# One block on one core: the output projection of an attention group moved behind the first pair of score units of the next group

## Chip, cores and metric

The kernel runs on one core of a Trainium2 chip. The metric is the device time of one execution in microseconds (us). A core has five engines that run apart and meet only at semaphores: TensorE (PE), VectorE (DVE), ScalarE (ACT), GpSimd (POOL) and SyncE (SP, which here issues transfers).

## The reference, cut to what matters

2048 tokens (8 rows of 256, six classes) are embedded by convolutions and a layer norm to vectors of 192. Then an attention part and an expert part follow, each behind a layer norm and each added to the residual. The change lies in the attention part. Its heart is:

```python
q = feature_map(x @ Wq); k = feature_map(x @ Wk); v = x @ Wv   # elu + 1, 4 heads of 64
...
S = S + k_i v_i^T;  z = z + k_i                                # running sums over a row
out_i = (q_i S) / max(q_i z, 1e-6)
...
h = h + (out @ Wo) * sigmoid(x @ Wg)
```

Because the running sums cover the tokens up to i, this is causal attention with scores q.k and no softmax: the scores of a row of 256 tokens, masked below the diagonal, times the values with a column of ones beside them, give numerator and denominator.

## The kernel before, in words

**Tiling.** The 2048 tokens are 16 tiles of 128; four tiles are a group (`GROUPS` is 4), so a group has 512 tokens, two rows. `attention(g, before, more)` is written once for each engine. It runs for g = 0, then in a hardware loop for g = 1 and 2, then for g = 3 (`before` is false for group 0, `more` is false for group 3). After group 3 come router, shared expert and the routed experts, from about 128 us to the end.

**A software pipeline by hand.** Each engine's `attention(g)` holds work of three groups: that of group g itself; the tail of group g - 1 (denominators, reciprocals, division, output projection, gate, residual, third layer norm); and the head of group g + 1 (embedding, two layer norms, transposes to `xt`). There is no scheduler. Every engine executes its own list in the order in which it is written, and one waiting instruction holds up all behind it.

**TensorE, L1247.** In a group: `keys_queries(g, 0)` (L1159), `denominators(g - 1)` (L1132), `keys_queries(g, 1)`, `embed(g + 1)` (L1085), `spread(g - 1)` (L1140: transposes of the reciprocals `recB` into banks 4 and 5), `values_gates(g)` (L1169: four tiles of values and gates, alternately in banks 2 and 3), `output(g - 1)` (L1179: the projection of `oT` with `wo`; tiles 0 and 1 into bank 2, tiles 2 and 3 into bank 3), then eight score units. `scores(g, n)` (L1110) makes units n and n + 1 into banks 4 and 5; `weighted(g, n)` (L1121) multiplies the masked scores of unit n with the values. Ahead of the last weighted units stand `transposes(g + 1)` (L1093, L1096), which turn the normed embedding `xn` of the next group into banks 0 and 1.

**The waits around the change.** `output` waits for the four divisions of `divide(g - 1)` (`s_nrm`, L754), and for ScalarE's evictions of values and gates: tile 2 to free bank 2, tile 3 to free bank 3 (`s_vg`). The first `scores` waits for `s_phi` alone; that banks 4 and 5 are free of what `spread` put there follows before the change from the fact that `output`, ahead of it, has waited for the divisions, which read them. `scores(g, 2)` waits until ScalarE has copied units 0 and 1 out of banks 4 and 5 into `sT` (`s_ev`, L542).

**VectorE, L802.** In a group it makes the features `kphi` and `qphi` (L734), the reciprocals `den`, `rec`, `recB` (L741 to L747), the second pair of features, the divisions (L754), the first statistics of group g + 1, and then, in this order:

```python
if before:
    gated(g - 1, (0, 1))          # L763, waits for the first half of output (s_wo)
if more:
    scaled_by_gamma(g + 1)        # L706
if before:
    gated(g - 1, (2, 3))          # L763, waits for the second half
if more:
    embedding_norm(g + 1)         # L712
    statistics(1, g + 1, ...)     # L693 to L698
    normed(g + 1)                 # L721: xn, for which transposes(g + 1) wait
```

After them come `residual(g - 1)` (L771), `low(g + 1)` (L726, L728) and the third statistics of group g - 1. In group 3 the part for g + 1 falls away.

**ScalarE, L569.** Features, embedding copies, values and gates (L525, L528), then the copies of the scores with, between them, the high parts of expert weights (L566), the numerators (L561) and, in `high(g + 1)`, the copies of the transposes to `xt` (L507, L509). In group 3 two of the L566 copies stand between the gates and the first score copy.

**GpSimd, L412.** In groups 1 to 3 it begins with three `low_chunk` (L409, subtractions over 128 x 768 between two SBUF tensors), then `rsqrt` and masks (L402). What releases it to them is `rsqrt(2, g - 1)` at the end of its part of the group before, which waits for VectorE's third statistics.

Of the kernel before, what the change touches and what calls it, by code (L numbers as in the profile page):

```python
# [49 lines left out]
def tower(nc, windows, classes, conv_w, tok_mask, gamma, beta, w_qk, w_vg, w_o, ident_in, w_gu, w_dn, w_sdn,  # L50
# [5 lines left out]
    with ctx:  # L56
# [3 lines left out]
        def sem(name):  # L60
            return ctx.enter_context(nc.semaphore(name))
# [164 lines left out]
        s_nrm = sem("s_nrm")  # L226
# [853 lines left out]
        def _(pe):  # L1080
            def embed(g):
                pe.wait_ge(s_oh, g + 1)
                wait(pe, s_lo, 2 * g)
                for t in range(GT):
                    mm = pe.matmul(bank[t // 2][:, (t % 2) * D:(t % 2 + 1) * D], onehot[:, t * P:(t + 1) * P],  # L1085
                                   cwr[:, :], start=True, stop=True)
                    if t % 2:
                        mm.then_inc(s_conv, 1)

            def transposes(g):  # L1090
                pe.wait_ge(s_xn, GT * g + GT)
                for t in range(GT):
                    mm = pe.transpose(bank[0][:, t * P:(t + 1) * P], xn[:, t, 0:P], ident[:, :])  # L1093
                mm.then_inc(s_T, 1)
                for t in range(GT):
                    mm = pe.transpose(bank[1][0:D1, t * P:(t + 1) * P], xn[:, t, P:D], ident[:, :])  # L1096
                mm.then_inc(s_T, 1)

            def scores(g, n):

                pair, b = n // 4, n // 2 % 2
                if n >= 2:
                    pe.wait_ge(s_ev, 8 * g + n)
                if n % 4 == 0:
                    pe.wait_ge(s_phi, 4 * g + (2 if n == 0 else 4))
                for kt in range(2):
                    o = b * S + kt * P
                    for odd in range(2):
                        r = slice(odd * HD, odd * HD + HD)
                        mm = pe.matmul(bank[4 + odd][:, kt * S:kt * S + S - kt * P], kphi[r, pair, o:o + P],  # L1110
                                       qphi[r, pair, o:b * S + S], start=True, stop=True)
                        if kt:
                            mm.then_inc(s_sc, 1)

            def weighted(g, n):
                hd, b = 2 * (n // 4) + n % 2, n // 2 % 2
                if b == 0:
                    wait(pe, s_nd, 4 * g + hd - 1)
                pe.wait_ge(s_mask, 8 * g + n + 1)
                for kt in range(2):  # L1120
                    mm = pe.matmul(bank[6 + hd % 2][:, b * S + kt * P:b * S + S], vp[:, 2 * b + kt, hd, :],  # L1121
                                   sT[:, n % 4, kt * S:kt * S + S - kt * P], start=kt == 0, stop=kt == 1)
                mm.then_inc(s_pv, 1)

            def denominators(g):

                for hd in range(HEADS):
                    wait_apart(pe, s_nd, 4 * g + hd + 1)
                    r = HD if hd % 2 == 0 else 0
                    for t in range(GT):  # L1130
                        c = 384 + 2 * t + hd // 2
                        mm = pe.transpose(bank[4 + hd % 2][:, c:c + 1], numden[r:r + 1, hd, t * P:(t + 1) * P],  # L1132
                                          ident[r:r + 1, r:r + 1])
                mm.then_inc(s_denT, 1)

            def spread(g):
                pe.wait_ge(s_recB, g + 1)
                for pair in range(2):
                    for t in range(GT):
                        mm = pe.transpose(bank[4 + pair][:, t * P:(t + 1) * P],  # L1140
                                          recB[:, t, 2 * pair:2 * pair + 2, :].rearrange("p h c -> p (h c)"),
                                          ident[:, :])
                    mm.then_inc(s_recT, 1)

            def keys_queries(g, pair):


                if pair == 0:
                    pe.wait_ge(s_hi, 2 * g + 1)
                for m in (2 * pair, 2 * pair + 1):  # L1150
                    if m < 2:
                        wait(pe, s_vg, 12 * g - 3 + 3 * m)
                    else:
                        pe.wait_ge(s_act, 8 * g + 2 * m - 2)

                    for k, (x, w) in enumerate(pieces(xt, wqk, slice(m * P, (m + 1) * P), slice(0, GN))):
                        if m == 0 and k in (2, 3):
                            pe.wait_ge(s_lo, 2 * g + k - 1)
                        mm = pe.matmul(bank[2 + m % 2][:, :], w, x, start=k == 0, stop=k == 4)  # L1159
                    mm.then_inc(s_proj, 1)  # L1160

            def values_gates(g):
                for t in range(GT):
                    if t < 2:
                        pe.wait_ge(s_act, 8 * g + 6 + 2 * t)
                    else:
                        pe.wait_ge(s_vg, 12 * g + 3 * t - 3)
                    for k, (x, w) in enumerate(pieces(xt, wvg, slice(0, 448), slice(t * P, (t + 1) * P))):
                        mm = pe.matmul(bank[2 + t % 2][:, 0:448], x, w, start=k == 0, stop=k == 4)  # L1169
                    mm.then_inc(s_proj, 1)  # L1170

            def output(g, last):
                pe.wait_ge(s_nrm, 4 * g + 4)
                for t in range(GT):
                    if t % 2 == 0 and not last:

                        pe.wait_ge(s_vg, 12 * (g + 1) + (9, 12)[t // 2])
                    for k in range(2):
                        mm = pe.matmul(bank[2 + t // 2][:, (t % 2) * D:(t % 2 + 1) * D], oT[:, k, t * P:(t + 1) * P],  # L1179
                                       wo[:, k, :], start=k == 0, stop=k == 1)  # L1180
                    if t % 2:
                        mm.then_inc(s_wo, 1)

            def transposes3(g):
                pe.wait_ge(s_x3, GT * g + GT)
                wait(pe, s_lo3, 2 * g)
                for t in range(GT):
                    mm = pe.transpose(bank[0][:, t * P:(t + 1) * P], x3[:, g * GT + t, 0:P], ident[:, :])
                mm.then_inc(s_T3, 1)
                for t in range(GT):  # L1190
                    mm = pe.transpose(bank[1][0:D1, t * P:(t + 1) * P], x3[:, g * GT + t, P:D], ident[:, :])
                mm.then_inc(s_T3, 1)
# [54 lines left out]
            def attention(g, before, more):  # L1247
                keys_queries(g, 0)
                if before:
                    denominators(g - 1)  # L1250
                keys_queries(g, 1)
                if more:
                    embed(g + 1)
                if before:
                    spread(g - 1)
                values_gates(g)
                if before:
                    output(g - 1, False)
                for n in range(0, 8, 2):
                    scores(g, n)  # L1260
                    if n == 6 and more:
                        transposes(g + 1)
                    if n in (2, 6) and not more:
                        transposes3(n // 4)
                    if n >= 2:
                        if n == 2:
                            pe.wait_ge(s_vg, 12 * g + 12)
                        weighted(g, n - 2)
                        weighted(g, n - 1)
                weighted(g, 6)  # L1270
                weighted(g, 7)
# [17 lines left out]
            pe.wait_ge(s_wlo, 2)  # L1289
            pe.wait_ge(s_const, 4)  # L1290
            attention(0, False, True)
            with pe.Fori(1, GROUPS - 1) as g:
                attention(g, True, True)
            attention(GROUPS - 1, True, False)


# [199 lines left out]
```

## Time and profile before

| | us |
|---|---|
| median of 3 runs | 336.48 (333.54 to 338.31) |
| the profiled execution, its own time | 335.99 |
| its span in the trace | 334.2 |

The span runs from the first to the last recorded instruction; 1.8 us lie around it. In the rows, a line begins with start and duration in us; "xN" merges N instructions of one form, and the bracket at the end is the idle time of the engine before them, with what released it. A matmul record's duration includes its way through the array, so the chain of the work that ended last, which is cut from one release to the next, is the better source for the time a step takes on TensorE. "PEclk" is the granted TensorE clock as a share of 2.4 GHz; 0.50 is the lower level of 1.2 GHz.

### The profile page before, as it was taken

The numbers are of one execution on the slowest core, as the hardware profiler recorded it, in microseconds if no ns is written. First come the engines' busy times: TensorE is split into PE (matmuls) and PEld (weight loads), VectorE is DVE, ScalarE is ACT, GpSimd is POOL, SyncE is SP. The second block draws the span as 40 slices with busy tenths as digits, with TensorE's granted clock in tenths as the row PEclk, the third lists the DMA queues.
The fourth block names the chain that finished last, engine by engine and source line by source line (L and its number), as shares of the span: only waits on it lengthen the run. The fifth ranks groups of instructions, "written<-read, shape, count | busy, mean of one in ns | idle before, by whom it ended". The sixth has DMA issues, their size and how long they took to land.

```text
span 334.2 us, 5780 instructions
## 1 busy us (share of the span) xinstructions
PE 285.7 (86%) x1702; PEld 251.8 (75%) x1703; DVE 196.7 (59%) x526; ACT 150.4 (45%) x355; POOL 135.9 (41%) x149
## 2 busy tenths in 40 slices
PE   1668998987897999999599999498799799899990
PEld 1646887867785887777488988398798799898890
DVE  2756669789678865776846232054555556552485
ACT  3238875754574576138012022025465565554240
POOL 0701551472339262011457777101533543545142
PEclk9999999995998999999699999789999999999996
DMA  6999150013003105000112222311422422211692
GB/s 180 237 214 210 37 166 1 3 47 94 0 0 97 47 2 208 5 2 0 48 49 71 79 76 82 97 36 37 130 81 75 116 84 83 85 49 60 183 320 89
DMA packets 25164, 29.07 MB, mean 87 GB/s; under 512 B 3175, under 2 KB 21178, under 8 KB 25142
## 3 DMA queue, kind: packets, MB, share of 16 engines
q1 hardware_dynamic: 21624, 21.72, 24.9%
q0 software_dynamic: 3408, 7.00, 6.1%
q8 instruction: 12, 0.20, 0.2%
q10 hardware_dynamic: 110, 0.08, 0.1%
q14 instruction: 10, 0.08, 0.1%
HBM read 16.36 MB, written 12.42 MB: 86 GB/s over the span
## 4 chain that ended last, share of the span: by engine, by line
PE 58%; DVE 13%; issue 9%; POOL 7%; DMA 6%; ACT 3%; SPq 2%; DVEq 0%; POOLq 0%; ACTq 0%
PE bank L1359 11%; PE bank L1225 8%; PE bank L1377 7%; PE bank L1169 4%; POOL sorted_x L462 4%; PE bank L1121 4%; PE bank L1159 3%; PE bank L1179 3%; PE bank L1243 3%; DMA wgu<-routed 3%; PE bank L1110 2%; POOL rstd L396 2%; PE bank L1140 2%; PE bank L1198 1%; PE bank L1347 1%
## 5 line engine op out<-in xcount | busy, mean ns | idle before, releaser
L471 POOL DMA_INDIRECT routed<-ys,dest x39 | 37.9, 972 | 61.9 <-ACT ys L651 31.5
L1225 PE MATMUL bank<-x3t,wgu 128*128 128x512 f32 x240 | 59.9, 406 | 0.0
L1225 PEld LDWEIGHTS bank<-x3t,wgu 128*128 128x128 f32 x240 | 45.7, 193 | 10.3
L606 ACT ACTIVATE sg<-bank 128x512 f32<-128x512 f32 x24 | 14.3, 598 | 63.0 <-PE bank L1225 62.9
L396 POOL TENSOR_TENSOR rstd<-var_eps,half_neg 128x4 f32<-128x4 f32 (+1 forms) x12 | 13.1, 1088 | 63.0 <-DVE var_eps L698 62.9
L462 POOL DMA_INDIRECT sorted_x<-x,pos x32 | 31.7, 992 | 16.2 <-issue 15.9
L1243 PE MATMUL bank<-wsdn,hid 128*128 128x192 f32 x192 | 34.6, 340 | 0.0
L799 DVE TENSOR_TENSOR hid<-bank,sg 128x512 f32<-128x512 f32 x24 | 16.5, 689 | 30.1 <-ACT sg L606 26.2
L1243 PEld LDWEIGHTS bank<-wsdn,hid 128*128 128x128 f32 x192 | 33.6, 201 | 0.5
L1028 DVE TENSOR_TENSOR hs<-bank,sgs 128x192 f32<-128x192 f32 x39 | 13.9, 357 | 25.4 <-ACT sgs L644 24.8
L409 POOL TENSOR_TENSOR wgu<-stage,wgu 128x768 f32 (+1 forms) x12 | 23.9, 2006 | 6.6 <-ACT wgu L566 6.6
L1359 PE MATMUL bank<-wgu,xst_odd 128*128 x90 | 18.8, 349 | 7.3 <-issue 7.3
L1377 PEld LDWEIGHTS bank<-wdn,hsT 128*128 128x128 f32 x195 | 24.4, 191 | 0.2
L1377 PE MATMUL bank<-wdn,hsT 128*128 x195 | 24.5, 277 | 0.0
L1121 PE MATMUL bank<-sT,vp 128*128 128x128 f32 (+1 forms) x128 | 23.6, 333 | 0.0
L1121 PEld LDWEIGHTS bank<-sT,vp 128*128 128x128 f32 x128 | 20.2, 191 | 2.5
L644 ACT ACTIVATE sgs<-bank 128x192 f32<-128x192 f32 x39 | 12.9, 331 | 20.4 <-PE bank L1359 19.9
L1359 PEld LDWEIGHTS bank<-wgu,xst_odd 128*128 128x128 f32 x90 | 15.2, 188 | 8.8 <-issue 8.8
L1359 PE MATMUL bank<-wgu,xst_even 128*128 x105 | 21.8, 349 | 0.0
L1159 PE MATMUL bank<-xt,wqk 128*128 128x512 f32 x80 | 20.9, 404 | 0.7 <-ACT xt L507 0.3
L402 POOL TENSOR_SCALAR_AFFINE_SELECT sT<-sT 128x256 f32<-128x256 f32 x32 | 13.4, 436 | 18.4 <-ACT sT L542 18.4
L1169 PE MATMUL bank<-wvg,xt 128*128 128x448 f32 x80 | 20.4, 415 | 0.5 <-ACT gt L528 0.5
(156 smaller groups left out, 535.8 us busy)
## 6 DMA issues: line engine op xcount, KB each, us to landing
stage<-w_gu_dram SPq DMA_DIRECT2D x12, 384.0 KB, 3.2
sorted_x<-zero SPq DMA_DIRECT2D x1, 3763.5 KB, 24.8
xs<-sorted_x SPq DMA_DIRECT2D x39, 96.5 KB, 2.2
wgu<-routed SPq DMA_DIRECT2D x8, 384.0 KB, 6.6
stage<-w_dn_dram SPq DMA_DIRECT2D x4, 384.0 KB, 4.7
out_dram<-h SPq DMA_DIRECT2D x16, 96.0 KB, 2.1
ids<-windows_dram SPq DMA_DIRECT2D x4, 198.0 KB
routed<-ys,dest POOLq DMA_INDIRECT x39
```

The lines of the kernel that those rows point to most:

```text
L396: pool.tensor_tensor(out, var, half_neg[:, :], ALU.pow).then_inc(s_rs[k], 1)
L409: pool.tensor_tensor(wgu[:, 1::2, at], stage[:, j, :, :], wgu[:, 0::2, at].bitcast(F32), ALU.subtract).then_inc(s_glo, 1)
L462: pool.indirect_dma_start(out=sorted_x, out_offset=bass.IndirectOffsetOnAxis(ap=pos[:, k, t:t + 1].bitcast(U32), axis=0), in_=x3[:, t, :], ...
L471: pool.indirect_dma_start(out=routed, out_offset=bass.IndirectOffsetOnAxis(ap=dest[:, odd, j:j + 1].bitcast(U32), axis=0), in_=ys[:, odd, ...
L799: dve.tensor_tensor(hid[:, m, :], bank[3 + 2 * (m % 2)][:, :], sg[:, m % 2, :], ALU.mult).then_inc(s_hid, 1)
L1121: mm = pe.matmul(bank[6 + hd % 2][:, b * S + kt * P:b * S + S], vp[:, 2 * b + kt, hd, :], sT[:, n % 4, kt * S:kt * S + S - kt * P], start= ...
L1159: mm = pe.matmul(bank[2 + m % 2][:, :], w, x, start=k == 0, stop=k == 4)
L1169: mm = pe.matmul(bank[2 + t % 2][:, 0:448], x, w, start=k == 0, stop=k == 4)
L1225: mm = pe.matmul(bank[2 + 2 * (m % 2) + k][:, :], w, x, start=n == 0, stop=n == 4)
L1243: mm = pe.matmul(shared_at(g, t), hid[:, m, t * P:(t + 1) * P], wsdn[:, m, :], start=m == 0, stop=m == HTILES - 1)
L1359: mm = pe.matmul(bank[2 + j][:, 0:CHUNK], x, w, start=n == 0, stop=n == 4)
L1377: mm = pe.matmul(down_bank(j, not more), x, w, start=n == 0, stop=n == 4)
```

## The change

The output projection of group g - 1 now follows the first pair of score units of group g. Since those scores write banks 4 and 5 and no longer have `output` and its wait ahead of them, the wait for the divisions is put ahead of them by itself.

```diff
                 values_gates(g)
                 if before:
-                    output(g - 1, False)
+                    pe.wait_ge(s_nrm, 4 * g)
                 for n in range(0, 8, 2):
                     scores(g, n)
+                    if before and n == 0:
+                        output(g - 1, False)
                     if n == 6 and more:
                         transposes(g + 1)
```

TensorE in the loop over groups 1 and 2, before: from the fourth tile of values and gates (L1169) through the output projection (L1179, two halves) to the first score units (L1110) and the second (the one that waits for `s_ev`).

```order
L1169 MATMUL bank<-wvg,xt 128x448 [waits s_vg]
L1169 MATMUL bank<-wvg,xt 128x448 x4
L1177 REGISTER_ALU [waits s_nrm]
L1179 MATMUL bank<-wo,oT 128x192 [waits s_vg]
L1179 MATMUL bank<-wo,oT 128x192 x3
L1177 REGISTER_ALU
L1179 MATMUL bank<-wo,oT 128x192 [waits s_vg]
L1179 MATMUL bank<-wo,oT 128x192 x3
L1105 ISA
L1110 MATMUL bank<-qphi,kphi 128x256 [waits s_phi]
L1110 MATMUL bank<-qphi,kphi 128x256
L1110 MATMUL bank<-qphi,kphi 128x128 x2
```

The same place after the change, from the fourth tile's last matmuls on.

```order
L1169 MATMUL bank<-wvg,xt 128x448 x4
L1258 REGISTER_ALU
L1105 REGISTER_ALU [waits s_nrm]
L1110 MATMUL bank<-qphi,kphi 128x256 [waits s_phi]
L1110 MATMUL bank<-qphi,kphi 128x256
L1110 MATMUL bank<-qphi,kphi 128x128 x2
L1177 REGISTER_ALU [waits s_nrm]
L1179 MATMUL bank<-wo,oT 128x192 [waits s_vg]
L1179 MATMUL bank<-wo,oT 128x192 x3
L1177 REGISTER_ALU
L1179 MATMUL bank<-wo,oT 128x192 [waits s_vg]
L1179 MATMUL bank<-wo,oT 128x192 x3
```

The four score matmuls have passed the eight of the output projection; the wait for the divisions stands ahead of both. In group 3, behind the loop, the same move, from the difference of the two lists:

```order
 L1169 MATMUL bank<-wvg,xt 128x448 x4
+L1110 MATMUL bank<-qphi,kphi 128x256 [waits s_phi,s_nrm]
+L1110 MATMUL bank<-qphi,kphi 128x256
+L1110 MATMUL bank<-qphi,kphi 128x128 x2
 L1179 MATMUL bank<-wo,oT 128x192 [waits s_vg,s_nrm]
 L1179 MATMUL bank<-wo,oT 128x192 x3
 L1179 MATMUL bank<-wo,oT 128x192 [waits s_vg]
 L1179 MATMUL bank<-wo,oT 128x192 x3
-L1110 MATMUL bank<-qphi,kphi 128x256 [waits s_phi]
-L1110 MATMUL bank<-qphi,kphi 128x256
-L1110 MATMUL bank<-qphi,kphi 128x128 x2
 L1110 MATMUL bank<-qphi,kphi 128x256 [waits s_ev]
```

The second pair of score units, which waits for `s_ev`, stood directly behind the first; now the eight output matmuls lie between them. The lists of the other engines are as before.

## Rows read from the trace of the kernel before

**Rows 1.** Who TensorE waited for, 0 to 150 us: total, times, longest

```profile
PE bank L1140 <- DVE recB L747: 5.4, 2, 3.3
PE bank L1110 <- ACT sT L542: 3.8, 4, 1.0
PE bank L1093 <- DVE xn L721: 2.8, 3, 1.9
```

**Rows 2.** Chain that ended last, in order of time (start, us, what): groups 1, 2, 3

```profile
48.86 0.88 PE bank L1140 x8
49.74 4.07 PE bank L1169 x20
53.81 2.61 PE bank L1179 x16
56.42 0.90 PE bank L1110 x8
...
77.16 1.97 PE bank L1140 x8
79.13 5.82 PE bank L1169 x20
84.95 2.60 PE bank L1179 x16
...
106.33 1.67 PE bank L1140 x8
108.00 5.07 PE bank L1169 x20
113.07 2.66 PE bank L1179 x16
```

**Rows 3.** Timeline of group 1, 53 to 65 us, five of its rows

```profile
55.27 0.62 DVE L763 SCALAR_TENSOR_TENSOR gt<-gt,bank 128x192 f32 x2 [0.25 <-PE bank L1179]
56.15 1.40 DVE L706 SCALAR_TENSOR_TENSOR emb<-emb,mv,gam 128x192 f32<-128x192 f32 x4 [0.26 <-POOL rstd L396]
...
58.22 0.93 PE L1110 MATMUL bank<-qphi,kphi 64*128 64x256 f32 x8 [0.95 <-ACT sT L542]
...
62.94 0.92 PE L1110 MATMUL bank<-qphi,kphi 64*128 64x256 f32 x8
...
64.30 0.66 PE L1093 MATMUL bank<-ident,xn 128*128 128x128 f32 x4 [0.44 <-DVE xn L721]
```

**Rows 4.** Timeline of group 2, 86 to 97 us, four of its rows

```profile
86.41 0.62 DVE L763 SCALAR_TENSOR_TENSOR gt<-gt,bank 128x192 f32 x2 [3.34 <-PE bank L1179]
...
95.08 0.42 PEld L1093 LDWEIGHTS bank<-ident,xn 128*128 128x128 f32 x4 [0.27 <-DVE xn L721]
...
95.41 0.86 ACT L542 ACTIVATE sT<-bank 128x384 f32<-128x384 f32 x2
...
96.15 0.61 ACT L507 ACTIVATE xt<-bank 128x512 fp32r<-128x512 f32 x1
```

**Rows 5.** Timeline of group 3, 113 to 118 us, two of its rows

```profile
113.65 1.59 ACT L566 ACTIVATE wgu<-stage 128x768 fp32r<-128x768 f32 x2
...
117.54 0.93 PE L1110 MATMUL bank<-qphi,kphi 64*128 64x256 f32 x8 [0.95 <-ACT sT L542]
```

**Rows 6.** Timeline of POOL and DVE at the start of groups 2 and 3

```profile
70.27 6.28 POOL L409 TENSOR_TENSOR wgu<-stage,wgu 128x768 f32 x3
70.41 2.24 DVE L734 SCALAR_TENSOR_TENSOR kphi<-ex,xp 128x512 f32<-128x512 f32 x1 [0.33 <-ACT ex L516]
...
101.11 0.69 DVE L734 SCALAR_TENSOR_TENSOR kphi<-ex,xp 128x512 f32<-128x512 f32 x1
101.40 6.55 POOL L409 TENSOR_TENSOR wgu<-stage,wgu 128x768 fp32r<-128x768 f32 x3
```

**Rows 7.** Windows: busy us (x) of PE, PEld, DVE, ACT, POOL; PEclk, DMA share, GB/s

```profile
77.00:80.00 3.00, 2.84 (x11) 2.76 (x12) 2.93 (x6) 0.25 (x1) 0.00 (x0) 0.50 0.48 133
108.00:112.00 4.00, 4.00 (x16) 3.52 (x16) 3.87 (x7) 1.34 (x6) 0.00 (x0) 0.74 0.48 133
```

## The prediction

> **What bounds the kernel now.** I read three views. First the waits of TensorE over the attention part [rows 1]: it stands idle for the score copies four times, once in each group, 3.8 us in all, for the reciprocals twice, 5.4 us (3.3 in group 2, so 2.1 in group 3), and for `xn` ahead of the next group's transposes. Then the chain that ended last [rows 2]: through groups 1 to 3 it runs along TensorE from `spread` over the values and the output projection to the scores. So what TensorE waits for here is paid in full, and work taken out of its idle time is not. Third, the timeline around the places that the change moves [rows 3 to 6], where one sees for each wait what would be late next.
>
> The change aims at the wait for the score copies: 0.95 us between the first pair of scores and the second [rows 3, 5]. It occurs in groups 1, 2 and 3, where the change applies, and in group 0, where it does not.
>
> **Part 1: the gap that goes.** Nothing is added to or removed from the matmuls; one wait and a register instruction more stand ahead of the scores, three times in all. Before, TensorE did output (2.61), scores (0.90), and then waited for ACT to copy both units; output began at 53.81 and the second pair at 58.22 [rows 2, 3], 4.41 us. Now it does scores (0.90) and output (2.61) and can go on at 53.81 + 3.51 = 57.32, since ACT, free soon after the last gate, copies the two units (0.86 for two copies [rows 4]) while output runs. The gain for TensorE is 0.90 in group 1 and, by the same lengths, in group 2. In group 3 ACT first has two weight copies, 113.65 to 115.24 [rows 5], then the scores, to 116.10; TensorE reaches the second pair at 113.07 + 0.90 + 2.66 = 116.63, still later, and was there at 117.54 before: gain 0.91. The extra wait costs nothing: output had the same wait at this place, and TensorE did not stand on it in any group of the list [rows 1].
>
> **Part 2: who waits for the output projection.** What moved ahead of it makes it 0.90 us later, and VectorE waits for its first half. In group 1 `gated` began at 55.27, right behind it, and was done at 55.89; then `scaled_by_gamma` began at 56.15, which had waited for POOL [rows 3]. Now `gated` begins at 56.17 and ends at 56.79: the POOL cover of 0.28 is gone and `scaled_by_gamma` is late by some 0.62. In group 2 VectorE stood 3.34 us waiting for this half [rows 4] and nothing else, so all 0.90 goes into VectorE's list. Behind it stand the embedding norm, statistics and `xn` of the next group, one behind the other, and for `xn` waits `transposes(g + 1)` on TensorE.
>
> That is the wait that is late next. In group 1 the last scores ended at 62.94 + 0.92 = 63.86 and the transposes began at 64.30, released by `xn`. Now TensorE is there at 62.96 and `xn` comes 0.62 later: the transposes begin at 64.92, after 1.96 us of idle time in place of 0.44. In group 2 they began at 95.08, also released by `xn` [rows 4]; now at 95.98, after some 1.9 us of idle time. The gap saved in these two groups is thus lost again and VectorE's delay comes on top: +0.62 and +0.90. Group 3 has no group behind it; its `gated` feeds the residual and the third layer norm of group 2, whose transposes come two score pairs later, and I cost it at nothing: -0.91. If that cover were gone it could cost 0.9 at most, the size of the shift. Sum of parts 1 and 2: +0.62 + 0.90 - 0.91 = +0.61.
>
> **Part 3: POOL and VectorE at the start of group 3.** In group 2 POOL begins its three weight subtractions at 70.27, VectorE's `kphi` starts at 70.41 and takes 2.24 us. In group 3 `kphi` starts at 101.11, 0.29 ahead of POOL at 101.40, and takes 0.69 [rows 6]. That is a race, and it decides how long TensorE waits for `recB`: from the start of POOL's three to `spread` it is 77.16 - 70.27 = 6.89 in group 2, where the three operations of VectorE that count (`kphi`, `qphi`, `recB`) meet one POOL operation each; in group 3 it was only 106.33 - 101.40 = 4.93, because one had slipped through ahead [rows 2, 6].
>
> The change moves this race. At the end of group 2 ACT was behind: the last two score copies ran from 95.41 to 96.27, and so the copy to `xt` began at 96.15 [rows 4], though the first four transposes (0.66) were done at 95.74. Now the score copies are 0.90 earlier and the transposes 0.90 later, and ACT is free: the copy can begin 0.35 us sooner after the transposes. With it come `low`, the third statistics, POOL's `rsqrt` and its weight subtractions, all 0.35 earlier against TensorE, while `kphi` depends on TensorE and stays. Counted against TensorE, POOL then begins at 101.05 and `kphi` at 101.11: it is caught, by 0.06 us. `spread` comes at 101.05 + 6.89 = 107.94 in place of 106.33: +1.61. (Group 2 is caught before and after.) From the rows this lies between 0, if `kphi` still slips through, and 1.61; group 2's own lead of 0.14 is the nearest row and was enough, so I take 1.61.
>
> The Trainium skill, page "GPSIMD Engine Reference", section "Key points", speaks against the change at this place: GpSimd shares its SBUF interfaces with VectorE, and a VectorE instruction with two SBUF inputs contends with it. By that rule `kphi`, which reads `ex` and `xp1` from SBUF, pays as soon as POOL is first, and the change would cost 1.61 here; a reading by idle shares alone would leave it out. The trace agrees with it at 2.24 against 0.69 [rows 6].
>
> **Part 4: the clock.** After 3.3 us of idle time in group 2 the granted clock was 0.50 (1.2 GHz) from 77 to 80, after 2.1 in group 3 it was a mean 0.74 from 108 to 112 [rows 1, 7]. `spread` and the values took 1.97 + 5.82 = 7.79 in group 2, 6.74 in group 3 and 4.95 at full clock in group 1 [rows 2]. With a wait of 3.7 in group 3 the extra is between 0 (as it was) and 1.05 (as group 2); I take the middle, 0.5, since the length of the slow stretch differs between the only two cases there are. The new idle times of 1.96 and 1.9 us ahead of the transposes are a little under the 2.1 that preceded a slow stretch; each could bring one, priced by group 3 at 6.74 - 4.95 = 1.79. Below, it could bring nothing; I take nothing for them. The first would moreover fall mostly into the time in which `kphi` waits for POOL anyhow in group 2.
>
> **Sum.** +0.61 + 1.61 + 0.5 = +2.7 us. Against the profiled execution's own 335.99 (span 334.2 and 1.8 around it) that is 338.7. This execution lies 0.5 below the median of 336.48, and the three runs alone spread over 4.8 us. A measurement tells about 2%, 6.7 us, from no change.
>
> **Rivals.**
> 1. *`kphi` still slips through.* A lead of 0.06 is less than any in the rows, and POOL's starts are rough. Then only parts 1 and 2 are left: 335.99 + 0.61 = 336.6. Against it: 0.06 is what is left after a shift of 0.35, and any slowness of TensorE before it makes `kphi` later and POOL the winner.
> 2. *The gain passes through.* If VectorE had slack between `gated` and `xn` after all, all three gaps would be won: -0.90 - 0.90 - 0.91 = -2.7, with the clock as before 333.3. For it: only `gated` and four embedding operations are directly late. Against it: both transposes were released by `xn` already before [rows 3, 4]; it would need a slack of 0.9 that the rows do not show.
> 3. *The clock falls at one new idle time*, at group 2's transposes, where nothing absorbs it: 338.7 + 1.8 = 340.5. For it: 1.9 is near 2.1. Against it: four waits of 0.95 and less passed with no such stretch [rows 1, 3].
> 4. *Slower: it falls at both, and group 3 gets the long stretch too.* +0.61 + 1.61 + 1.05 + 2 x 1.79 = +6.9: 342.9, 2% over. The mechanism is the idle time ahead of the transposes, which the change lengthens from 0.44 to 1.96; it decides once such a gap is enough to lose the full clock, and if `kphi` in group 2 does not hide it.
>
> The Trainium skill prices this too: page "TensorE: Matmul & The Clock Gate", section on the HAM clock gate, puts the penalty at the throttled time times (1 - K/N), half of a stretch at the half clock. By it a stretch as in group 3 costs what the row has, within the difference of a few tenths.
>
> **Chances.** Forecast as summed (`kphi` caught, clock about as before): 0.50. Rival 1: 0.22. Rival 2: 0.07. Rival 3: 0.14. Rival 4: 0.07. The likeliest gives 338.7. The range of 8 in 10 takes in the forecast with its clock bounds (338.2 to 339.3), rival 1 less the spread of the runs, and rival 3: 335.0 to 341.8. Faster by over 2% (under 329.7) needs more than all three gaps, 0.01; slower by over 2% (over 343.2) has half of rival 4, 0.04; the rest, 0.95, is within 2%.
>
> **What would show each step.** The wait of the second score pair for `sT` is gone in groups 1 to 3 and stays in group 0. In both loop groups the transposes are released by `xn` after about 1.9 to 2.0 us of idle time. `gated` begins 2.36 us after the end of the values in both loop groups, where it was 55.27 - 53.81 = 1.46 before. POOL's first weight subtraction in group 3 starts ahead of `kphi`, and `kphi` takes over 2 us. The wait for `recB` is about 3.3 in group 2 and 3.7 in group 3. I am wrong in part 2 if the transposes follow the scores closely; in part 3 if `kphi` takes 0.69; in part 4 if the clock is low behind the transposes.

## The result and the profile after

| | before | changed |
|---|---|---|
| median, us | 335.85 (4 runs) | 339.37 (338.39 to 342.38, 4 runs) |
| the profiled execution, us | 335.99 | 338.65 |
| ratio to before | | 1.014, 95% interval 1.010 to 1.019 |

The changed kernel is slower by 1 to 2%. The prediction was 338.7, within 2%. Some executions of a kernel lie over 1.5% above its fastest one: all medians in this text are over all executions, all ratios leave these slow ones out.

Who TensorE waited for from 0 to 152 us in the changed kernel (total, times, longest), to be read beside [rows 1]:

```profile
PE bank L1093 <- DVE xn L721: 8.1, 4, 3.4
PE bank L1140 <- DVE recB L747: 7.0, 2, 3.7
...
PE bank L1110 <- ACT sT L542: 1.0, 1, 1.0
```

Three of the four waits for the score copies are gone; the one left is group 0's, which the change does not touch. The wait for `xn` has grown, and so has the one for `recB`, whose longest is now 3.7. Of the 8.1 for `xn`, 3.4 is a wait in the start-up ahead of group 0 (1.9 before), which the change does not touch; its own part are two waits of 2.15 and 2.16, in groups 1 and 2. What was taken out at one place came back at two others.

The chain that ended last, for the steps of [rows 2]. Its columns are start, duration, what:

```profile
52.07 4.08 PE bank L1169 x20
56.15 0.85 PE bank L1110 x8
57.00 2.80 PE bank L1179 x16
...
80.34 1.97 PE bank L1140 x8
82.31 4.50 PE bank L1169 x20
86.81 0.85 PE bank L1110 x8
...
98.19 0.66 PE bank L1093 x4
...
111.00 1.97 PE bank L1140 x8
112.97 4.54 PE bank L1169 x20
117.50 0.85 PE bank L1110 x8
118.36 2.80 PE bank L1179 x16
121.16 0.85 PE bank L1110 x8
```

The order of lines shows the change: L1110 now stands ahead of L1179. In group 3 the second pair of scores comes 121.16 - 117.50 = 3.66 after the end of the values, where it was 117.54 - 113.07 = 4.47 [rows 2, 5].

The timeline of group 1 in the changed kernel, for [rows 3]:

```profile
58.65 0.62 DVE L763 SCALAR_TENSOR_TENSOR gt<-gt,bank 128x192 f32 x2 [1.29 <-PE bank L1179]
59.18 1.40 DVE L706 SCALAR_TENSOR_TENSOR emb<-emb,mv,gam 128x192 f32<-128x192 f32 x4
...
65.82 1.53 POOL L402 TENSOR_SCALAR_AFFINE_SELECT sT<-sT 128x256 f32<-128x256 f32 x4
65.89 1.57 DVE L721 TENSOR_SCALAR xn<-h,mv,rstd 128x192 f32 x4 [1.13 <-POOL rstd L396]
...
67.52 0.66 PE L1093 MATMUL bank<-ident,xn 128*128 128x128 f32 x4 [2.15 <-DVE xn L721]
```

`gated` begins 2.50 after the end of the values (1.46 before), `scaled_by_gamma` follows it with no wait for POOL, and the transposes stand 2.15 us idle until `xn` is there, where they stood 0.44 [rows 3]. The last line is the one to look for: the wait has changed its place and its releaser.

The start of group 3, and the copy to `xt` ahead of it, for [rows 4, 6]:

```profile
98.89 0.60 ACT L507 ACTIVATE xt<-bank 128x512 fp32r<-128x512 f32 x1 [1.58 <-PE bank L1093]
...
104.12 6.27 POOL L409 TENSOR_TENSOR wgu<-stage,wgu 128x768 fp32r<-128x768 f32 x3
...
104.22 2.28 DVE L734 SCALAR_TENSOR_TENSOR kphi<-ex,xp 128x512 f32<-128x512 f32 x1 [0.48 <-ACT ex L516]
```

ACT now waits for the transposes in place of being late for them, POOL starts 0.10 ahead of `kphi`, and `kphi` takes 2.28 where it took 0.69. The wait for `recB` in group 3 is 3.7, where it was 2.1; in group 2 it is 3.3 as before. The shift that decided the race is there too: the copy to `xt` begins 98.89 - 98.19 = 0.70 after the transposes, where it was 96.15 - 95.08 = 1.07 [rows 4].

Cut into steps on TensorE, two profiles of each kernel stand beside each other below. The second ones are from the experiments, and so is the kernel with the new order in group 3 only. Each number is a difference of two starts in such rows; "end of values" is the start of what follows them.

| step, us | before | before again | group 3 only | changed | changed again |
|---|---|---|---|---|---|
| start to first transposes (group 0) | 39.33 | 41.12 | 42.66 | 41.64 | 38.82 |
| end of values to transposes, group 1 | 10.49 | 10.39 | 10.50 | 11.37 | 11.38 |
| transposes to `spread`, group 2 | 12.86 | 12.95 | 12.84 | 12.82 | 12.82 |
| end of values to transposes, group 2 | 10.13 | 10.17 | 10.17 | 11.38 | 11.37 |
| transposes to `spread`, group 3 | 11.25 | 11.26 | 11.26 | 12.81 | 12.81 |
| end of values to second pair, group 3 | 4.47 | 4.68 | 3.65 | 3.66 | 3.65 |
| `spread` and values, group 2 (clock) | 7.79 | 6.70 | 6.76 | 6.47 | 6.75 |
| `spread` and values, group 3 (clock) | 6.74 | 5.59 | 6.73 | 6.50 | 6.77 |

The second to the sixth row repeat to about 0.1 us, though whole executions of one program lie several us apart; only the 4.68 differs by 0.2, from an execution in which the output projection first stood 0.43 for the divisions (shown below). These five rows give the account of the change: +0.9, 0, +1.2, +1.55 and -0.8, together +2.85 us. The first row is code that the change does not touch, and it moves by 3.8 us; the last two depend on the clock.

Over the two profiles of each kernel the account closes. Their spans are 334.2 and 333.1 before, 336.9 and 335.0 changed, a mean of +2.3. Of this +2.5 lies between the first transposes and the second score pair of group 3 (77.3 and 79.8 on average, the clock included), nothing ahead of it (40.2 both), and -0.2 in all that comes behind (216.2 and 215.9).

### The profile page after: what moved, and what is told of

It is laid out like the page before. It is cut to its first block, busy times and chain, and to the rows that moved or that the text cites. A ratio compares the mean times of both kernels' runs of the same rounds, so it can differ in the third digit from the quotient of the medians.

```text
span 336.9 us, 5783 instructions
## 1 busy us (share of the span) xinstructions
PE 285.8 (85%) x1702; PEld 251.6 (75%) x1703; DVE 200.0 (59%) x526; ACT 150.6 (45%) x355; POOL 135.3 (40%) x149
## 4 chain that ended last, share of the span: by engine, by line
PE 56%; DVE 15%; issue 13%; POOL 10%; DMA 2%; ACT 2%; SPq 0%; DVEq 0%; POOLq 0%; ACTq 0%
PE bank L1361 11%; PE bank L1225 8%; PE bank L1379 7%; POOL sorted_x L462 6%; PE bank L1159 4%; PE bank L1121 4%; PE bank L1169 4%; PE bank L1179 3%; DVE h L1064 3%; POOL rstd L396 2%; PE bank L1110 2%; PE bank L1140 2%; PE bank L1243 2%; PE bank L1198 1%; DVE h L712 1%
## 5 line engine op out<-in xcount | busy, mean ns | idle before, releaser
L1159 PE MATMUL bank<-xt,wqk 128*128 128x512 f32 x80 | 22.0, 424 | 0.4 <-ACT xt L507 0.3
L1169 PE MATMUL bank<-wvg,xt 128*128 128x448 f32 x80 | 18.6, 386 | 0.5 <-ACT gt L528 0.5
L1159 PEld LDWEIGHTS bank<-xt,wqk 128*128 128x128 f32 x80 | 15.3, 202 | 4.5 <-issue 0.6
```

## The experiments

The edits are given against the changed kernel, or against the one before where said.

### The new order in group 3 alone

```diff
+                late = before and not more
-                if before:
+                if late:
                     pe.wait_ge(s_nrm, 4 * g)
+                elif before:
+                    output(g - 1, False)
                 for n in range(0, 8, 2):
                     scores(g, n)
-                    if before and n == 0:
+                    if late and n == 0:
                         output(g - 1, False)
```

> The new order only in group 3; groups 1 and 2 as before. Theory A (the loss comes from the two loop groups: VectorE's late xn in both, and kphi of group 3 caught behind POOL; group 3's own edit is a gain): the step from the end of the values to the second score pair of group 3 takes 3.66 us in place of 4.47, kphi of group 3 stays at 0.69, and the time is 0.8 under the kernel before, ratio 0.998. Rival B (the new order costs something wherever it stands, a third of 3.5 us): 1.2 over before. Rival C (the difference of the two kernels comes from somewhere else, as start-up): no relation to this edit.

Measured: 337.60 median, ratio 1.006 (1.002 to 1.011). Two rows of the chain and one of VectorE's timeline:

```profile
115.42 0.85 PE bank L1110 x8
...
119.07 0.85 PE bank L1110 x8
```

```profile
103.47 0.69 DVE L734 SCALAR_TENSOR_TENSOR kphi<-ex,xp 128x512 f32<-128x512 f32 x1
```

The steps are as theory A had them: 3.65, and `kphi` at 0.69. The time is not: 0.998 was expected. The repeat of the kernel before, below, gave 1.007 against itself, so a gain of 0.8 us cannot be read from such a ratio, and the sign of this one is left open. Of the loss in the steps none appears here, so it belongs to the loop groups.

### The new order in groups 1 and 2 alone

The same edit with `late = before and more`.

> The new order only in groups 1 and 2; group 3 as before. Theory A: all of the loss and none of the gain: transposes 0.9 and 1.25 us later against the end of the values in groups 1 and 2, spread of group 3 1.6 later, so 3.7 over before at equal clocks, 0.8 over the changed kernel. Rival B: two thirds of the changed kernel's 3.5, 2.3 over before.

Measured: 339.35 median, ratio 1.013 (1.009 to 1.017), 4.3 us; theory A asked for 3.7, rival B for 2.3, and its interval of 2.9 to 5.8 leaves out B, though by less than one program differs from itself (below). TensorE's timeline, and the window behind the transposes (busy us and count of PE, PEld, DVE, ACT, POOL, then PEclk, DMA share, GB/s):

```profile
98.79 0.83 PE L1093 MATMUL bank<-ident,xn 128*128 128x128 f32 x4 [2.16 <-DVE xn L721]
```

```profile
98.00:102.00 4.00, 3.21 (x14) 2.80 (x15) 3.34 (x9) 1.19 (x2) 0.62 (x2) 0.64 0.00 0
```

This execution showed something the profile of the changed kernel had not: after 2.16 us of idle time ahead of the transposes the granted clock fell to 1.2 GHz for part of the window, a mean of 0.64, and `spread` of group 3 came 112.63 - 98.79 = 13.84 after the transposes in place of 12.81. That is rival 3 of the prediction, at 1.0 us and not 1.8: the transposes and weighted units took 5.40 in place of 3.72, but the wait for `recB` behind them was 3.07 in place of 3.69.

### POOL steps aside

```diff
                 if before:
+                    pool.memset(idle[:, :], 0.0)
                     for j in range(LANES):
                         low_chunk(g - 1, j)
```

> The changed kernel, and ahead of POOL's three weight subtractions a memset over 128 x 320 into a tile that nobody reads, some 0.3 to 0.4 us. Theory A (the race between kphi and POOL is decided by 0.1 to 0.2 us): POOL's first subtraction now starts after kphi in groups 2 and 3, kphi takes 0.69 in both, the wait for recB falls by 1.6 in each, and the kernel is 3.2 under the changed one, about level with before. Rival (recB is late for another reason, POOL has no hand in it): same as the changed kernel, or 0.4 slower.

Measured: 337.61 median, ratio 1.012 (1.007 to 1.017). The memset took 0.37. Group 3 of the timeline:

```profile
104.29 0.69 DVE L736 SCALAR_TENSOR_TENSOR kphi<-ex,xp 128x512 f32<-128x512 f32 x1 [0.48 <-ACT ex L518]
...
109.51 1.09 PE L1142 MATMUL bank<-ident,recB 128*128 128x128 f32 x8 [2.14 <-DVE recB L749]
```

`kphi` is back at 0.69, and `spread` comes 109.51 - 98.25 = 11.26 after the transposes, exactly as before the change, where it was 12.81. A delay of POOL by 0.37 us thus wins 1.55 on TensorE: the race was the cause of this part. In group 2 the gain did not come, and the rows say why:

```profile
66.38 1.07 PE L1095 MATMUL bank<-ident,xn 128*128 128x128 f32 x4 [2.16 <-DVE xn L723]
...
74.16 1.39 DVE L736 SCALAR_TENSOR_TENSOR kphi<-ex,xp 128x512 f32<-128x512 f32 x1 [1.49 <-ACT ex L518]
```

```profile
67.00:70.00 3.00, 3.00 (x13) 2.58 (x12) 2.09 (x6) 1.19 (x2) 0.00 (x0) 0.52 0.00 0
```

The clock fell to a mean of 0.52 here too, after the wait for `xn` in group 1. TensorE was late, `kphi` was late with it, and POOL had long begun. The expected 3.2 us were half wrong: the mechanism holds in group 3, and no gain of the kernel as a whole is shown. From the first transposes to the second pair of group 3 it took 79.65, as the changed kernel (79.5 and 80.0).

### `gated` behind the norm

```diff
-                if before:
-                    gated(g - 1, (0, 1))
                 if more:
                     scaled_by_gamma(g + 1)
-                if before:
-                    gated(g - 1, (2, 3))
-                if more:
                     embedding_norm(g + 1)
                     statistics(1, g + 1, ...)
                     normed(g + 1)
                 if before:
+                    gated(g - 1)
                     residual(g - 1)
...
                 weighted(g, 7)
+                if before:
+                    pe.wait_ge(s_wog, 4 * g)
```

> The changed kernel, and in VectorE's list gated(g - 1), which waits for the output projection, moved behind the norm that makes xn (with a wait of TensorE for it at the end of the group, so that banks 2 and 3 are free). Theory A: xn no longer waits for the output projection; transposes come 1.35 us earlier in group 1 and 2.1 in group 2, where they then follow the scores closely; low and the third statistics come about 1 us later after the transposes, so POOL starts later and kphi slips through in groups 2 and 3, 1.6 each. Together 6.7 under the changed kernel, about 332.7 on the scale of the profiled runs. Rival (VectorE has slack between gated and xn, so the move is worth nothing): same as the changed kernel.

Measured: 333.91 median, ratio 0.9965 (0.993 to 1.000): 5.6 to 6.0 us under the changed kernel by the two ratios of that one, 6.7 expected. TensorE's timeline:

```profile
63.12 0.66 PE L1089 MATMUL bank<-ident,xn 128*128 128x128 f32 x4 [0.71 <-DVE xn L721]
...
90.95 0.66 PE L1089 MATMUL bank<-ident,xn 128*128 128x128 f32 x4 [0.21 <-DVE xn L721]
```

The waits for `xn` fall from 2.15 each to 0.71 and 0.21 by taking VectorE's wait for the output projection out of the way of `xn`, and nothing else. `kphi` took 0.69 in both groups. Part 2 of the prediction is thereby shown: there was no slack between `gated` and `xn`. The 6.7 were not met as they were made up, though. The second pair of features met POOL in place of `kphi`, so the waits for `recB` fell from 3.29 and 3.69 to 2.12 and 2.61 only, by 1.2 and 1.1 and not 1.6 each; and in this profile the clock stayed at 2.4 GHz in group 3, which gave back 0.9.

### The kernel before, unchanged

> The kernel before, unchanged, against itself: how far two times of one program differ here. Theory A: ratio 1.000 within 0.4%. A ratio as far from 1 as that of the kernel with the new order only in group 3 (1.006) would say that this one is noise of start-up and clock. A second profile of the same program also shows whether the lead of kphi over POOL at the start of group 3 (0.29 us) and the waits for recB (3.3, 2.1) repeat, and how far the time to the first transposes in group 0 (39.33) moves by itself.

Measured: 336.11 median, ratio 1.007 (1.002 to 1.012) of a program to itself. The stated intervals are too narrow for differences under about 0.7%; the medians, 336.11 and 335.12, differ by 0.3% only. In the second profile `kphi` was again ahead of POOL in group 3, by 0.24, and took 0.69, and the waits for `recB` were 3.4 and 2.15. One thing did not repeat: behind the 2.15 the granted clock stayed full, where it had been a mean 0.74 behind 2.13 [rows 7]. TensorE's timeline and the window:

```profile
107.16 1.09 PE L1140 MATMUL bank<-ident,recB 128*128 128x128 f32 x8 [2.15 <-DVE recB L747]
...
112.75 2.87 PE L1179 MATMUL bank<-wo,oT 128*128 128x192 f32 x16 [0.43 <-DVE oT L754]
```

```profile
108.00:112.00 4.00, 4.00 (x23) 3.51 (x21) 3.91 (x5) 2.00 (x9) 0.78 (x1) 1.00 0.57 175
```

`spread` and values so took 5.59 in place of 6.74, although TensorE, being faster, now had to wait 0.43 for the divisions. Over all profiles the first transposes began between 38.2 and 42.7 us, in code that all kernels share.

### The old order with `gated` late

The edit of VectorE's list as above, on the kernel before.

> The old order, output ahead of the scores, with gated behind the norm that makes xn. Theory A: xn is no longer late, but here it never was by much: 0.4 us in group 1 and 0.3 in group 2 are won, and POOL starts about 1 us later against kphi, so kphi slips through in group 2 too, 1.6: together 2.3 under before, ratio 0.993. The new order with the same edit (0.9965 measured) is then no better than this; if it were free, it should be 1.8 to 2.7 better by its three gaps. Rival (the edit of VectorE's list does all the good and the order none): same as the new order with it.

Measured: 333.76 median, ratio 0.999 (0.995 to 1.003), where 0.993 was expected. One row of TensorE's timeline and two of VectorE's:

```profile
81.27 2.86 PE L1175 MATMUL bank<-wo,oT 128*128 128x192 f32 x16 [2.16 <-DVE oT L754]
```

```profile
73.80 2.32 DVE L734 SCALAR_TENSOR_TENSOR kphi<-ex,xp 128x512 f32<-128x512 f32 x1
76.04 2.33 DVE L734 SCALAR_TENSOR_TENSOR qphi<-ex,xp 128x512 f32<-128x512 f32 x1
```

The first `kphi` of group 2 slipped through as expected (0.69), but POOL, now later, met the second pair of features instead, and the output projection waited 2.16 for the divisions behind them. The expectation had the wait for `recB` and missed this one. From the first transposes to the second score pair of group 3 this kernel takes 114.73 - 39.00 = 75.7 and the new order with the same edit 111.92 - 38.69 = 73.2: with `xn` out of the way the new order is ahead by 2.5 on TensorE, as against 2.5 behind without (79.8 against 77.3, the means of two profiles each). The 2.5 ahead is from one profile of each, and the two times, 333.76 and 333.91, show no difference.

### POOL's subtractions split, with both orders

Both kernels have `gated` late and

```diff
                     for j in range(LANES):
+                        if j == 1:
+                            pool.wait_ge(s_phi, 4 * g + 4)
                         low_chunk(g - 1, j)
```

The new order:

> The new order, gated late, and POOL's second and third weight subtraction wait for the second pair of features (s_phi), so that only the first can meet kphi, qphi or recB. Theory A (POOL's three subtractions make recB late): the waits for recB fall from 2.1 and 2.6 to 1.2 or less each, the clock stays full through values and gates, 2 to 4 us under the kernel without this wait: ratio to before 0.987 to 0.992. Rival (VectorE then meets POOL in the divisions instead, and the scores wait for them): same as without it.

The old order:

> The same two edits with the old order. Theory A: with xn and recB both out of the way, the only difference to the new order is the wait of the second score pair, 0.95 us in each of groups 1 to 3: this kernel is 1.8 to 2.7 slower than the new order with both. Rival (the new order has a cost of its own): not slower.

Measured: 327.79 (ratio 0.979, 0.973 to 0.985) and 328.78 (0.983, 0.978 to 0.989). Who TensorE waited for from 40 to 112 us, first in the new order, then in the old:

```profile
PE bank L1138 <- DVE recB L749: 2.7, 2, 1.7
PE bank L1091 <- DVE xn L723: 0.7, 1, 0.7
```

```profile
PE bank L1108 <- ACT sT L544: 2.9, 3, 1.0
PE bank L1138 <- DVE recB L749: 2.0, 2, 1.1
PE bank L1091 <- DVE xn L723: 0.4, 1, 0.4
```

Both lie about 2% under the kernel before, and 3% or more under the changed one; for the new order 0.987 to 0.992 was expected, with waits for `recB` of 1.2 or less, where one is 1.65. The 0.4 for `xn` in the second list is group 0's, whose transposes lie ahead of the window in the first. The order matters little: it removes 2.9 us of waiting for the score copies, and the other waits grow by 1.5 (`recB` by 0.75, `xn` of group 1 by 0.7), while scores and output together take 0.14 longer in each group. From the first transposes to the second pair of group 3 it is 69.1 against 69.9. I expected 1.8 to 2.7 between them; that was wrong. The cover had moved once more, to `recB` and `xn`. The clock stayed full here: `spread` and values took 5.15 to 5.17 in both groups of both kernels.

### The changed kernel, unchanged

> The changed kernel, unchanged. Theory A: slower than before by 2.2 us of late xn and caught kphi at equal clocks, plus whatever the clock takes after the new idle times of 2.1 us: ratio 1.007 to 1.014, with kphi caught in both loop groups (2.2 us) and transposes released by xn after 2.1 us. The program against itself gave 1.007 by chance, so a ratio near that would leave the sign of the change to the steps of the profiles. Rival (the first measurement was such a chance and the change is worth nothing): 0.995 to 1.003.

Measured: 340.28 median, ratio 1.013 (1.009 to 1.018), profile in the table above. The loss repeats, and both times it lies above the 0.7% of the program against itself. In the profile `kphi` was caught in both groups (2.20 and 2.27) and the transposes waited 2.15 and 2.16 for `xn`, as expected.

### A filler in the new gap

```diff
                     if n == 6 and more:
+                        if before:
+                            for _ in range(5):
+                                pe.matmul(bank[0][:, 0:D], zero[:, 0:P], zero[:, 0:D], start=True, stop=True)
                         transposes(g + 1)
```

> The changed kernel with five matmuls of zeros (128 x 192) ahead of the transposes of groups 1 and 2, about 1.6 us of work in the 2.1 us in which TensorE waits there for xn. Theory A: they lie in the wait, so the transposes come at the same time, and the clock cannot fall after that gap as it did in the profiles of the kernel with the order changed in the loop only (group 2) and of the one where POOL steps aside (group 1): granted clock 1.00 for the 3 us behind both transposes; time as the changed kernel's or up to 1 us less. Rival (the low clock behind the transposes comes from the long waits for recB, not from this gap): it can still fall there. Rival 2: the filler delays the transposes, 0.5 us or more slower.

Measured: 340.16 median, ratio 1.011 (1.006 to 1.016). TensorE's timeline in group 1, then the windows behind both transposes:

```profile
61.85 1.89 PE L1266 MATMUL bank<-zero 128*128 128x192 f32 x10
64.08 0.66 PE L1093 MATMUL bank<-ident,xn 128*128 128x128 f32 x4 [0.33 <-DVE xn L721]
```

```profile
64.00:68.00 4.00, 3.92 (x26) 3.68 (x27) 3.62 (x11) 1.84 (x4) 0.00 (x0) 1.00 0.00 0
96.00:100.00 4.00, 4.00 (x26) 3.73 (x27) 3.54 (x10) 1.91 (x4) 0.00 (x0) 1.00 0.00 0
```

The filler lay wholly in the wait (transposes 25.87 after those of group 0, as in the changed kernel), and the clock stayed at 2.4 GHz. This excludes rival 2 of the expectation. It doesn't prove that the filler kept the clock: without it the clock also stayed in six of eight such gaps (four profiles with two each). The time shows no gain that could be told from none.

### Both split kernels again

The new order:

> The new order with gated late and POOL's subtractions split, again, beside the old order with the same edits on one chip. Theory after the profiles: of the 2.7 us of the three gaps only 0.8 is left, because waits for recB grow (1.06 and 1.65 against 0.90 and 1.06) and xn binds group 1: 0.8 us under the old order, ratio 0.998 between the two; 0.979 to before.

The old order:

> The old order with the same edits, on the same chip: 0.98 to 0.985 of before, 0.8 us over the new order. Rival: no difference, or the other sign.

Measured on one chip: 328.82 (ratio 0.977, 0.973 to 0.981) and 327.93 (0.976, 0.971 to 0.981). The steps repeat: 69.1 and 69.9. In the times the two orders can't be told apart: here the sign is the other one.

## Why the prediction was right or wrong

**Part 1, the gap that goes: right in kind.** The gain in group 3 was 0.81 and not 0.91, against the first profile of the kernel before (1.03 against the second, with its wait for the divisions): scores and output take 0.85 + 2.80 = 3.65 together, not 3.51. That the extra cost lies in the register and wait instructions now between the two was not tried.

**Part 2, the late `xn`: right in its mechanism, too small in size.** +0.88 and +1.24 where I had +0.62 and +0.90. From rows, in group 1: `scaled_by_gamma` begins 3.03 after the end of the values, 0.69 later than before and not 0.62, and `xn` takes 1.57 in place of 1.40. POOL's four masks, which stood in two pairs before, now run together beside it. In group 2 the same two parts are 1.05 and 0.17. That moving `gated` behind `xn` shrinks the wait to 0.71 and 0.21 is the proof of the mechanism.

**Part 3, the race: right.** 0.06 of lead forecast, 0.10 found; +1.61 forecast, +1.56 measured; removed by 0.37 us of delay on POOL. The sentence of the Trainium skill on the shared SBUF interfaces (page "GPSIMD Engine Reference", section "Key points"), by which a VectorE instruction with two SBUF inputs contends with GpSimd, agrees with this trace: 2.28 and 0.69 us for the same instruction, by who is first by 0.1 to 0.2 us.

**Part 4, the clock: wrong, both ways.** The step that failed is "I take the middle, 0.5", a price by the length of the wait for `recB`. `spread` and values of group 3 took 6.50, 6.77 and 6.73 after the longer wait of 3.69 (changed, changed again, filler), and 6.74, 5.59, 6.73 and 6.70 after waits of 2.13 to 2.15 (before, before again, group 3 only, POOL aside). The means differ by 0.2, and that comes from the one execution in which the clock did not fall. Nor is the upper bound, the 7.79 of [rows 2], a matter of the wait: after the same 3.3 to 3.4 in group 2 the step took 7.79, 7.98 and 7.72 in three profiles (before, groups 1 and 2 only, filler) and 6.47 to 6.76 in four. What decides between the two stays open.

"I take nothing for them", for the new idle times ahead of the transposes, was too low: the clock fell behind two of eight. One cost 1.0; the other, in the kernel where POOL steps aside, about 0.5 (13.69 to `spread`, against 12.82 in the changed kernel and 0.37 of memset) and the gain that was expected there. Over four executions that is 0.4 each. So 0.5 stood where some 0.2 shows, and nothing where some 0.4 shows. The two errors nearly cancel, and that the forecast lies close to the measured median of 339.37 is in this part luck. The penalty formula that the prediction takes from the Trainium skill's page "TensorE: Matmul & The Clock Gate" stands in that page's section "Terms".

**The sum.** The forecast was +0.61 for parts 1 and 2, +1.61 for part 3 and +0.5 for part 4. The steps give +1.3, +1.55 and 0.4 for the falls, +3.2 in all: what part 2 lacked was in good part made up by the 0.5 of part 4, which stood for something else. The ratios of 1.013 and 1.014 say 4.4 to 4.8, the medians 3.5 and 3.9 (335.85 to 339.37 and, in the repeat, 336.35 to 340.28). The difference of 0.3 to 1.6 is less than what one program shows against itself (1.007, 2.3 us), and stays open. The profiled execution's own +2.66 is no confirmation of the +2.7 forecast: its first transposes were 2.3 us later by start-up alone, and its clock in group 2 was kinder by 1.3.

**The rivals.** 1 (`kphi` slips through) fell in every profile of the new order with the old VectorE list, except where POOL was delayed. 2 (the gain passes through) fell by the 2.15 us in front of both transposes. 3 happened in one execution in four at the place it named. 4 did not happen.

## What to carry to other kernels

A gap on the bounding engine can be filled with work from ahead of it only if nobody is waiting for that work: ask first who waits for what is being moved back, and whether that engine's next result is already the thing that ends a wait. Where two engines meet with a lead of some tenths of a us, a shift of that size elsewhere decides steps of 1.5 us; read the leads off the timeline and carry them through the change. And compare steps between fixed points in two profiles of each kernel: those in which the clock stays full repeat to about 0.1 us where whole runs differ by 4, and those in which it can fall moved by 1 us and more.

## What the runs showed of the hardware

Where `kphi` began after one of POOL's subtractions over 128 x 768, by 0.06 to 0.19, it took 2.19 to 2.32 in place of 0.69. Having begun later is not enough, though. In the old order with `gated` late and the split, `qphi` followed `kphi` without a gap, 0.32 behind POOL's start, and was not slowed; POOL's subtraction took 2.70, where the five from 101.4 on in the kernel before took 1.8 to 2.3:

```profile
72.28 2.70 POOL L409 TENSOR_TENSOR wgu<-stage,wgu 128x768 f32 x1
72.60 0.68 DVE L736 SCALAR_TENSOR_TENSOR qphi<-ex,xp 128x512 f32<-128x512 f32 x1
```

A smaller effect came with POOL's masks, where `xn` took 1.57 in place of 1.40 in four instructions.

The granted clock fell after idle times of 2.16 us on TensorE in some executions and not in others, with the same work ahead of it. In or behind the waits of 2.1 to 3.7 for `recB` in the ten profiles without the split it fell to 1.2 GHz in 17 of 19; in or behind those of 0.90 to 1.65 in the four with it, in none of eight.

Start-up moved the first transposes between 38.2 and 42.7 us. In the changed kernel's profile one row of it reads:

```profile
12.66 2.23 DVE L712 SCALAR_TENSOR_TENSOR h<-emb,rstd,bet 128x192 f32<-128x192 f32 x1
```

It had met POOL's subtraction of `wvg`, which began at 12.51; in the profile of before POOL began it at 13.33, and no such row is there.
